# The V projection is moved into the chunk loop of the Q and K projections

### What is the reference?

```python
def _L0_attn_ref(latents, ln_gamma, ln_beta, Wq, Wk, Wv, Wo):
    x = (latents - mu) * rsqrt(var + 1e-05) * ln_gamma + ln_beta
    q = (x @ Wq).reshape(b, s, HEADS, DIM_HEAD).transpose(0, 2, 1, 3)
    k = (x @ Wk).reshape(b, s, HEADS, DIM_HEAD).transpose(0, 2, 1, 3)
    v = (x @ Wv).reshape(b, s, HEADS, DIM_HEAD).transpose(0, 2, 1, 3)
    scale = 1.0 / np.sqrt(np.sqrt(DIM_HEAD))
    scores = jnp.einsum('bhqd,bhkd->bhqk', q * scale, k * scale)
    weights = jax.nn.softmax(scores, axis=-1)
    out = jnp.einsum('bhqk,bhkd->bhqd', weights, v)
    return out.transpose(0, 2, 1, 3).reshape(b, s, HEADS * DIM_HEAD) @ Wo

x = x + _layernorm(_L0_attn_ref(_layernorm(x), ...))
x = x + _layernorm(_L0_ffn_ref(_layernorm(x), ...))
```

### What does the change do?

The load of wv is issued right after those of wq and wk, into a tile of its own that lives beside them. After the 32 normalization tiles the kernel folds beta and gamma into wv (`bvr_sb` is bf16 now, and its broadcast matmul takes bf16 ones) and fills `v_sb` with ones. In the chunk loop, the 8 V tiles of a chunk are computed from the same `xat_sb` right after its 16 Q and K tiles. The second pass and its 64 transposed loads are gone. `exp_sb`, `qtc_sb`, `stage_sb` and `attnb_sb` are allocated later, over space that the projections used, and the first load of `qtc_sb` waits for the end of the V work.

```diff
--- before.py
+++ after.py
@@ -127,13 +127,12 @@
         perm = E(ExitStack())
         P = perm.enter_context
         ones2f = P(nc.sbuf_tensor("ones2f", [2, 128], F32))
+        ones1b = P(nc.sbuf_tensor("ones1b", [1, 128], BF16))
         ones128b = P(nc.sbuf_tensor("ones128b", [128, 1], BF16))
         ones128f = P(nc.sbuf_tensor("ones128f", [128, 64], F32))
         bias_cols = P(nc.sbuf_tensor("bias_cols", [128, NP], F32))
         mur_sb = P(nc.sbuf_tensor("mur_sb", [128, CT], F32))
         muk_sb = P(nc.sbuf_tensor("muk_sb", [128, CT], F32))
-        stage_sb = [P(nc.sbuf_tensor(f"stage{i}", [128, 512], F32)) for i in range(4)]
-        attnb_sb = [P(nc.sbuf_tensor(f"attnb{i}", [64, 512], BF16)) for i in range(2)]
         qm_sb = P(nc.sbuf_tensor("qm_sb", [1, 2 * NP * QC], F32))
         qkm_sb = P(nc.sbuf_tensor("qkm_sb", [1, 2 * NP], F32))
         prod_sb = P(nc.sbuf_tensor("prod_sb", [1, NP], F32))
@@ -154,6 +153,7 @@
 
         ph = Emit()
         ph.op("vector", lambda e: e.memset(ones2f[:], 1.0))
+        ph.op("vector", lambda e: e.memset(ones1b[:], 1.0))
         ph.op("vector", lambda e: e.memset(ones128b[:], 1.0))
         ph.op("vector", lambda e: e.memset(ones128f[:], 1.0))
         ph.op("vector", lambda e: e.memset(ceps2_sb[:], EPS * EPS))
@@ -168,8 +168,6 @@
         p2core = E(ExitStack())
         Pc = p2core.enter_context
         kT_sb = Pc(nc.sbuf_tensor("kT_sb", [128, NP * S], BF16))
-        exp_sb = Pc(nc.sbuf_tensor("exp_sb", [128, 3072], BF16))
-        qtc_sb = Pc(nc.sbuf_tensor("qtc_sb", [128, NP * 512], BF16))
         ps_sc = Pc(nc.psum_tensor("ps_sc", [128, 2048], F32))
         ps_o = [Pc(nc.psum_tensor(f"ps_o{i}", [128, 512], F32)) for i in range(2)]
         ps_bcj = Pc(nc.psum_tensor("ps_bcj", [128, 512], F32))
@@ -186,6 +184,9 @@
         wk_sb = Rw(nc.sbuf_tensor("wk_sb", [128, CT * D], BF16, side="right"))
         qstage_sb = [Rw(nc.sbuf_tensor(f"qstage{i}", [128, 512], BF16, side="right")) for i in range(4)]
         bqk_sb = Rw(nc.sbuf_tensor("bqk_sb", [128, 2 * NP], F32, side="right"))
+        wv_sb = Rw(nc.sbuf_tensor("wv_sb", [128, CT * D], BF16, side="right"))
+        bvr_sb = Rw(nc.sbuf_tensor("bvr_sb", [1, D], BF16, side="right"))
+        bvb_sb = Rw(nc.sbuf_tensor("bvb_sb", [128, D], BF16, side="right"))
         r_p1 = ExitStack()
         Rp = r_p1.enter_context
         x_sb = Rp(nc.sbuf_tensor("x_sb", [128, 4 * D], F32, side="right"))
@@ -200,6 +201,11 @@
                       a=w_hbms[wn][c * 128:(c + 1) * 128, :]:
                       e.dma_start(out=o, in_=a), inc=d_w1, k=16)
         w1_loaded = d_w1.n
+        for c in range(CT):
+            ph.op("gpsimd", lambda e, o=wv_sb[:, c * D:(c + 1) * D],
+                  a=w_hbms["wv"][c * 128:(c + 1) * 128, :]:
+                  e.dma_start(out=o, in_=a), inc=d_wv, k=16)
+        wv_loaded = d_wv.n
 
         apply_chk = []
         xa_w_chk = []
@@ -290,6 +296,53 @@
         p1_dxa = tuple(s.n for s in d_xa)
         p1_ss = s_s.n
 
+        ph.wait("tensor", d_wv, wv_loaded)
+        ph.wait("tensor", d_wc, consts_loaded)
+        ph.wait("tensor", s_v, fold1.get("cp_vec", 0))
+        bvcp = 0
+        for ec in range(EC):
+            if bvcp:
+                ph.wait("tensor", s_v, bvcp)
+            for c in range(CT):
+                ph.op("tensor", lambda e, c=c, ec=ec, st=(c == 0), sp=(c == CT - 1):
+                      e.matmul(ps_o[0][0:1, 0:512], bcolb_sb[:, c:c + 1],
+                               wv_sb[:, c * D + ec * 512: c * D + ec * 512 + 512],
+                               start=st, stop=sp),
+                      inc=(s_t if c == CT - 1 else None))
+            ph.wait("vector", s_t)
+            ph.op("vector", lambda e, ec=ec:
+                  e.tensor_copy(bvr_sb[0:1, ec * 512:(ec + 1) * 512], ps_o[0][0:1, 0:512]),
+                  inc=s_v)
+            bvcp = s_v.n
+        fold2_mm_t = s_t.n
+        for ec in range(EC):
+            ph.wait("tensor", s_v, bvcp)
+            ph.op("tensor", lambda e, ec=ec:
+                  e.matmul(ps_o[0][:, 0:512], ones1b[:],
+                           bvr_sb[0:1, ec * 512:(ec + 1) * 512], start=True, stop=True),
+                  inc=s_t)
+            ph.wait("vector", s_t)
+            ph.op("vector", lambda e, ec=ec:
+                  e.tensor_copy(bvb_sb[:, ec * 512:(ec + 1) * 512], ps_o[0][:, 0:512]),
+                  inc=s_v)
+            bvcp = s_v.n
+        ph.wait("vector", s_t, fold2_mm_t)
+        for c in range(CT):
+            ph.op("vector", lambda e, c=c:
+                  e.tensor_scalar_mul(wv_sb[:, c * D:(c + 1) * D], wv_sb[:, c * D:(c + 1) * D],
+                                      gcol_sb[:, c:c + 1]),
+                  inc=(s_v if c == CT - 1 else None))
+        fold2_done = s_v.n
+
+        r_p1.close()
+        v_sb = Pc(nc.sbuf_tensor("v_sb", [128, NT * HW], BF16))
+        ph.wait("vector", s_s, p1_ss)
+        for _i4 in range(4):
+            ph.wait("vector", d_x[_i4], d_x[_i4].n)
+            ph.wait("vector", d_xa[_i4], p1_dxa[_i4])
+        ph.op("vector", lambda e: e.memset(v_sb[:], 1.0), inc=s_v)
+        v_ones_done = s_v.n
+
         pj_uses = []
         nuse = 0
         xat_consumed_chk = {}
@@ -297,7 +350,7 @@
         qts_chk = {}
 
         norm_banks = [ps_w3, ps_bcj, ps_o[0], ps_o[1]]
-        norm_st = {"u": 0, "mm_chk": 0, "red_chk": fold1.get("cp_vec", 0), "buf": []}
+        norm_st = {"u": 0, "mm_chk": 0, "red_chk": bvcp, "buf": []}
 
         def emit_norm(idx_qm, dst_ap):
             norm_st["buf"].append((idx_qm, dst_ap))
@@ -385,8 +438,42 @@
                         pj_uses.append(s_pjv.n)
                         emit_norm(NP * QC + o * QC + ch, dst)
                     nuse += 1
+            ph.wait("tensor", s_v, fold2_done)
+            if ch == 0:
+                ph.wait("tensor", s_v, v_ones_done)
+            for it in range(4):
+                for ec in range(EC):
+                    bank = nuse % 4
+                    if nuse >= 4:
+                        ph.wait("tensor", s_pjv, pj_uses[nuse - 4])
+                    for c in range(CT):
+                        ph.op("tensor", lambda e, b=bank, c=c, it=it, ec=ec, pxt=pxt,
+                              st=(c == 0), sp=(c == CT - 1):
+                              e.matmul(ps_sc[:, b * 512:(b + 1) * 512],
+                                       xat_sb[:, (pxt * CT + c) * 512 + it * 128:
+                                              (pxt * CT + c) * 512 + it * 128 + 128],
+                                       wv_sb[:, c * D + ec * 512: c * D + ec * 512 + 512],
+                                       start=st, stop=sp),
+                              inc=(s_pjt if c == CT - 1 else None))
+                    ph.wait("vector", s_pjt)
+                    itile = ch * 4 + it
+                    hh0 = ec * (512 // dh)
+                    ph.op("vector", lambda e, b=bank, itile=itile, hh0=hh0, ec=ec:
+                          e.tensor_tensor(
+                              v_sb[:, itile * HW + hh0 * 65: itile * HW + (hh0 + 8) * 65]
+                              .rearrange("p (h ee) -> p h ee", ee=65)[:, :, 0:64],
+                              ps_sc[:, b * 512:(b + 1) * 512]
+                              .rearrange("p (h ee) -> p h ee", ee=64),
+                              bvb_sb[:, ec * 512:(ec + 1) * 512]
+                              .rearrange("p (h ee) -> p h ee", ee=64),
+                              ALU.add),
+                          inc=s_pjv)
+                    pj_uses.append(s_pjv.n)
+                    nuse += 1
             xat_consumed_chk[ch] = s_pjt.n
         pass1_pjt = s_pjt.n
+        qkv_evac_done = s_pjv.n
+        qkv_mm_done = s_pjt.n
 
         ph.drain("vector")
         for j2 in range(2 * NP):
@@ -421,118 +508,14 @@
             bias_copy_chk = s_v.n
         bias_ready = s_v.n
 
-        r_p1.close()
         r_w1.close()
-
-        v_sb = Pc(nc.sbuf_tensor("v_sb", [128, NT * HW], BF16))
-        r_wv = ExitStack()
-        wv_sb = r_wv.enter_context(nc.sbuf_tensor("wv_sb", [128, CT * D], BF16, side="right"))
-        bvr_sb = r_wv.enter_context(nc.sbuf_tensor("bvr_sb", [1, D], F32, side="right"))
-        bvb_sb = r_wv.enter_context(nc.sbuf_tensor("bvb_sb", [128, D], BF16, side="right"))
-        ph.wait("gpsimd", s_pjt, pass1_pjt)
-        for _i4 in range(4):
-            ph.wait("gpsimd", d_x[_i4], d_x[_i4].n)
-            ph.wait("gpsimd", d_xa[_i4], p1_dxa[_i4])
-        ph.wait("gpsimd", s_v, s_v.n)
-        for _s in range(4):
-            ph.wait("gpsimd", d_qts[_s], d_qts[_s].n)
-        for c in range(CT):
-            ph.op("gpsimd", lambda e, o=wv_sb[:, c * D:(c + 1) * D],
-                  a=w_hbms["wv"][c * 128:(c + 1) * 128, :]:
-                  e.dma_start(out=o, in_=a), inc=d_wv, k=16)
-        wv_loaded = d_wv.n
-        for _s in range(4):
-            ph.wait("vector", d_qts[_s], d_qts[_s].n)
```

(33 more changed lines are left out.)

### Where does the old version spend its time?

The page is one execution under the profiler, slowest core; times in us unless marked ns, Lnnn a source line. Parts: engine busy times, 40 slices in busy tenths (PEclk is TensorE's granted clock), DMA queues, the critical chain, the costliest instruction groups (busy, mean ns, idle before and its releaser), DMA issues.

```text
span 3813.2 us, 38170 instructions; the slowest of 8 cores (3801.3 to 3813.2 us)
## 1 busy us (share of the span) xinstructions
PE 2950.3 (77%) x12230; PEld 934.2 (24%) x12324; DVE 1413.3 (37%) x1953; ACT 2390.3 (63%) x2675; POOL 107.7 (3%) x201
## 2 busy tenths in 40 slices
PE   0277749989888898888888988888888872577675
PEld 0132314222222222222222222222222220222232
DVE  3455663222142324233233223322324233445554
ACT  3400000699888888888898878979888870143433
POOL 1000000000000000000000000000000001000000
PEclk9999979999999999999999999999999985788897
DMA  7622222200000100101000010010010015233241
GB/s 171 171 45 46 50 48 57 45 10 5 25 29 18 36 25 26 37 17 32 25 33 23 21 39 30 17 43 17 30 34 27 17 49 107 47 100 66 62 104 67
DMA packets 173278, 176.62 MB, mean 46 GB/s; under 512 B 112656, under 2 KB 137232, under 8 KB 173088
## 3 DMA queue, kind: packets, MB, share of 16 engines
q1 hardware_dynamic: 145792, 100.71, 11.2%
q0 software_dynamic: 22688, 65.07, 6.5%
q10 hardware_dynamic: 4608, 8.39, 0.6%
HBM read 96.49 MB, written 67.14 MB: 43 GB/s over the span
## 4 chain that ended last, share of the span: by engine, by line
PE 59%; DVE 20%; issue 7%; ACT 5%; DMA 3%; SPq 3%; DVEq 2%; ACTq 1%; POOL 0%; POOLq 0%
PE ps_o L848 23%; PE ps_sc L782 16%; DVE stage L905 10%; PE ps_sc L356 6%; PE ps_sc L509 3%; PE ps_w L629 3%; SPq L1052 2%; PE ps_bcj L916 2%; DVEq L44 2%; PE ps_k L1139 2%; PE ps_o L875 2%; ACT exp_sb L860 1%; DMA wk_sb<-wk 1%; DVE sq_sb L311 1%; DVE stage L887 1%
## 5 line engine op out<-in xcount | busy, mean ns | idle before, releaser
L860 ACT ACTIVATE exp_sb<-ps_sc,bias_cols 128x1024 bf16<-128x1024 f32 x2048 | 2083.2, 1162 | 457.1 <-PE ps_sc L782 439.3
L848 PE MATMUL ps_o<-exp_sb,v_sb 128*65 128x512 bf16 x3840 | 1223.1, 401 | 18.6 <-DVE stage L887 18.6
L782 PE MATMUL ps_sc<-qtc_sb,kT_sb 64*128 64x512 bf16 x4096 | 821.5, 391 | 140.1 <-ACT exp_sb L860 40.3
L887 DVE COPY stage<-ps_o 65x512 f32<-65x512 f32 x128 | 82.2, 681 | 1434.8 <-PE ps_o L875 1434.8
L782 PEld LDWEIGHTS ps_sc<-qtc_sb,kT_sb 64*128 64x128 bf16 x4096 | 243.6, 93 | 1067.5 <-issue 1067.5
L848 PEld LDWEIGHTS ps_o<-exp_sb,v_sb 128*65 128x65 bf16 x3840 | 274.7, 111 | 493.2 <-issue 488.6
L905 DVE RECIPROCAL stage<-stage 1x512 f32<-1x512 f32 x112 | 367.1, 3314 | 5.1
L1111 PE MATMUL ps_wo<-wrt_sb,xrT_sb 128*128 128x512 bf16 x501 | 142.9, 446 | 148.6 <-DVE xkT_sb L1092 87.3
L402 ACT ACTIVATE nmag_sb<-prod_sb 1x8 f32<-1x8 f32 x1 | 0.2, 208 | 368.4 <-DVE prod_sb L398 368.4
L629 PE MATMUL ps_w<-wo_sb,at_sb 128*128 128x512 bf16 x483 | 143.0, 447 | 77.9 <-DVE wo_sb L637 64.6
L356 PE MATMUL ps_sc<-xat_sb,wq_sb 128*128 128x512 bf16 x500 | 123.7, 407 | 83.9 <-DMA xat_sb<-xa_h 82.8
(11 more groups left out here) (117 smaller groups left out, 1654.1 us busy)
## 6 DMA issues: line engine op xcount, KB each, us to landing
x_sb<-x SPq DMA_DIRECT2D x64, 512.0 KB, 5.0
x_h<-x1r_sb POOLq DMA_DIRECT2D x32, 512.0 KB, 2.9
x1c_sb<-x_h POOLq DMA_DIRECT2D x8, 2048.0 KB, 16.9
out<-ob_sb SPq DMA_DIRECT2D x8, 2048.0 KB, 9.9
xa_h<-xa_sb ACTq DMA_DIRECT2D x32, 256.0 KB, 4.9
qt_h<-qstage POOLq DMA_DIRECT2D x64, 128.0 KB, 2.2
qtc_sb<-qt_h SPq DMA_DIRECT2D x16, 512.0 KB, 4.5
attn_h<-attnb SPq DMA_DIRECT2D x128, 64.0 KB, 2.2
```

The costliest lines, as they stand in the source:

```text
L782: e.matmul(ps_sc[:, (bp + r2) * 512:(bp + r2 + 1) * 512], kT_sb[lo:lo + 64, pj * S + kt * 128: pj * S + (kt + 1) * 128], qtc_sb[lo:lo + 64 ...
L848: e.matmul(ps_o[r2][0:65, :], v_sb[:, ktg * HW + hh * 65: ktg * HW + hh * 65 + 65], exp_sb[:, eo + r2 * 512: eo + r2 * 512 + 512], start=s ...
L860: e.activation(exp_sb[:, eo:eo + 1024], ps_sc[:, bp * 512:(bp + 2) * 512], AF.Exp, bias=bias_cols[:, pj:pj + 1], scale=0.125),
L887: e.tensor_copy(stage_sb[si][0:65, :], ps_o[r2][0:65, :]), inc=s_aev)
```

### How fast was the old version?

| | |
|---|---|
| median of 2 timed runs | 3813.93 us (3812.95 to 3814.91) |
| the profiled execution's own time | 3814.88 us |
| its span on the slowest core | 3813.2 us (cores: 3801.3 to 3813.2) |
| TensorE matmuls busy | 2950.3 us (77%) |
| VectorE busy | 1413.3 us (37%) |
| ScalarE busy | 2390.3 us (63%) |
| transposed loads of the first pass, issued | 139.9 to 432.2 us |
| transposed loads of the second pass, issued | 467.8 to 674.6 us |
| V matmuls | 501 recorded, first start 579.2 us, last 692.8 us |

### What did the forecast say?

The prediction took TensorE's waits as the bound: the gap before attention gives back 53 us, the fill at the front costs 13. Sum -53 + 13 = -40 us, so 3774 us, range 3758 to 3796.

### Did it help?

The kernel needs nearly the same time, 0.3% less.

Beside the kernel before, the changed kernel takes 0.997 of the time, 95% interval 0.9957 to 0.9983: about 11 us less, and between 6 and 16. The forecast was 40 us.

The account below looks back on a forecast made before the run.

Parts of the forecast that it names:

- The gap between the K work and the V work: Between projections and attention: wv's load, the fill and the folds, called serial, leave; about 53 us given back.
- The fill was forecast to start at 145 us: Front, after layernorm: last tile written at 139.24 us, its store about 5 more, then the fill can start.
- The fill was forecast to take 27.7 us: Fill of v_sb, moved to the front: 27.7 us as before, holding VectorE until about 173 us.
- The fifth tile was forecast: TensorE's projections: fifth tile some 6.5 us after the fill, about 179.8 instead of 166.54, a loss of 13 us.
- The early load of wv: Front, DMA: free if queued behind wk, as engines idle about 60 to 82 us, more than wv's 17 us.
- Dropping the second set of 64 transposed loads: Second pass, for V: these transposes were hidden, so leaving them out gives nothing.
- The way in which it could have ended slower: Attention, some 2400 us, at a clock about 2% lower: +50 - 40, about 3825 us; no separate chance given.

### Why the direction was right and the size was not

Main cause: the change takes 52.8 us out of the gap in front of attention, but it puts the fill of `v_sb` with ones, 34.7 us of VectorE, between the normalization and the first evacuation of the Q and K work, where TensorE can go only four PSUM banks ahead. TensorE's fifth tile starts at 196.12 us instead of 166.54. That loss of 29.6 us is the fill: with only the ones columns filled (512 elements a partition instead of 33280), the fifth tile starts at 165.67 us, attention starts 31.0 us earlier on the mean of the cores, and the whole kernel takes 0.988 of the time before instead of 0.997.

Two lines of the kernel before tell what the forecast missed. The first stands in its chain of waits right ahead of the recorded fill; the second lists all 32 writes of normalized tiles, with the start of the last one:

```profile
529.47 7.01 issue
```

```profile
L279 ACT ACTIVATE xa_sb<-x_sb,nms_sb,sc x32: 1239/1240/1241, 10.1 to 150.8; 128x1024 bf16<-128x1024 f32 x32
```

Step by step:

- The gap between the K work and the V work was forecast to give back about 53 us. It gave 52.8: the gap was 62.9 us long, then 1.0 us from V to attention, and 11.1 us are left for the bias chain. Right. But wv's load, the fill and the folds were called all in series in it, and they were not: the load ran beside the fill (it landed at 546.4 us, the fill had VectorE from 529.5 to 564.2). With the fill made small in its old place attention started only 16.9 us earlier on the mean of the cores, since the load then ended last.
- The fill was forecast to start at 145 us, when the last normalized tile has been written and stored. It started at 155.3, and this step failed twice. It left out the folds of wv, which the change puts before the fill in VectorE's queue: with their waits for TensorE they have that queue from 144.3 to 155.3 us, and the fill begins where they end. And it read a link of the chain of waits as the last write of a normalized tile. The write at 137.99 us was the 28th of 32; the chain left ScalarE there only because that write released the last load of x and the transposed loads queued behind it. The last write started at 150.8 us (149.0 after the change), and its store landed at 154.0 us. Either one read rightly would have put the fill at 154 us or later; it took both to arrive at 145.
- The fill was forecast to take 27.7 us, by its record. It took 34.7 us: 27.8 recorded and 6.9 of idle time without a releaser before it. The kernel before showed the same pair, 7.01 us of "issue" and then the fill, and the forecast counted the second alone. With the same fill cut into 8 pieces the idle time was split as well, 0.8 us before each, and the total stayed at 34.7 us.
- The fifth tile was forecast 6.5 us behind the end of the fill and came 6.2 us behind it. Right. The two mis-sized terms make 10.3 + 7.0 = 17.3 us, and the loss was 29.6 - 13 = 16.6 us above the forecast; the rest is those 0.3 us and rounding.
- The early load of wv was forecast to be free. The load of wk, which the folds of wq and wk wait for, landed no later than before (first fold matmul at 57.8 us, 59.7 before), and the last normalized tile was written no later. Right.
- Dropping the second set of 64 transposed loads was forecast to give nothing. No run isolates it. From the fifth tile to the last V matmul, without the gap, core 0 took 463.7 us before and 464.0 after, and the second figure has some 2 us of matmuls at a lower clock in it, so there is room for some 2 us at most.
- The way in which it could have ended slower, attention at a lower granted clock because TensorE rests less before it, did not happen: from first to last exponential attention took 2423.6 us before, 2423.1 after and 2424.4 with the small fill, on the mean of the cores.

What stays open is the rest of the way from 21 us at the start of attention to 11 us (6 to 16) in the timed ratio. In the profiled executions the mean core gained 19.8 us and the slowest one 14.9; the time is set by the slowest of eight cores, and core 0 took 6.8 us longer in attention (2422.4, then 2429.2 us) while five of the others took 2 to 4 us less and two took 1 to 3 us more. The 17 executions of the changed kernel behind the ratio ranged from 3795.8 to 3812.1 us but for one at 3832.8. Their mean core took 3790.4 us, 16 us less than that of five executions of the kernel before timed in a later session (3806.4), and their slowest core came 13.3 us behind the mean core, against 11.9 there. So, as far as so few executions can say, some 5 of the 21 us are lost between the start of attention and the end of the mean core, and 1 to 2 more because the slowest core lies further behind it. Whether this scatter is chance or has to do with the change was not settled.

### What carries over to other kernels?

When work is moved out of a serial gap, list everything that has to move with it, and ask what the engine that does it would be doing in the new place; here a fill that ran half hidden behind a weight load (16.9 us of cost) was put in front of the evacuations that TensorE waits for (31.0 us). Fill only what is read and not overwritten: 512 of 33280 elements were enough. In the changed kernel that one edit started attention 31.0 us earlier, where the whole move with the full fill had given 21.3. In a chain of waits the last line of a kind need not be the last instruction of that kind; take the end of a stage from the instruction listing.

### What did the runs show of the hardware?

A contiguous fill's record starts late, in proportion to its size: 27.79 us recorded of 34.67 for 33280 elements, 3.52 of 4.34 for 4160, the rest standing before it as idle time with "issue", or with whatever engine happened to end then. The real rate was 960 elements a microsecond. The fill of 512 single elements, 65 apart, does not fit: 0.48 us recorded behind 1.80 us of idle time, 2.28 us where that rate would give 0.53. What the other 1.75 us are was not settled.

TensorE's granted clock fell while it waited for the fill and was still low when the work resumed. The changed kernel by stretches (us, busy time and count of PE, PEld, DVE, ACT and POOL, then the granted clock, DMA share and GB/s):

```profile
161.00:194.00 33.00, 0.00 (x0) 0.00 (x0) 31.74 (x9) 0.00 (x0) 2.19 (x4) 0.57 0.03 12
194.00:204.00 10.00, 9.69 (x31) 3.62 (x33) 4.46 (x7) 0.00 (x0) 1.08 (x2) 0.70 0.08 26
204.00:214.00 10.00, 7.23 (x34) 2.94 (x33) 6.32 (x12) 0.00 (x0) 1.08 (x2) 1.00 0.12 41
```

A mean of 0.57 without a matmul is a clock mostly at 1.2 of 2.4 GHz, and in the next 10 us it was 0.70. The first 31 matmuls after the wait took from 196.12 to 205.08 us, 9.0 us; the same 31 took 7.0 us before the change, from 166.54 us on, at a granted clock of 1.00. With the small fill they took 7.6 us, from 165.67 us on. So 1.4 to 2 us of the wait come again as slow matmuls. The Trainium skill, page TensorE: Matmul & The Clock Gate, Part 1, says that the throttled state is the default and that activity releases it; these stretches agree.
